# Causal attention's entry: first loads in the opening block, first projections in two banks, value rows in the heads' program

**Profiler page.** One profiled execution on the slowest core, in us unless ns is written; L12 is line 12 of the kernel. 1 busy time (PEld: TensorE's weight loads), 2 busy tenths in 40 slices (PEclk: granted clock), 3 DMA queues, 4 the chain that ended last, 5 costly groups with the idle time before them and its releaser, 6 DMA issues. The chain is left out here.

```text
span 1656.2 us, 36758 instructions
## 1 busy us (share of the span) xinstructions
PE 1459.3 (88%) x12580; PEld 927.0 (56%) x12580; DVE 1196.1 (72%) x3703; ACT 1123.4 (68%) x2689; POOL 449.3 (27%) x474
## 2 busy tenths in 40 slices
PE   4689899889899886589999999779999999999996
PEld 2256555556556554256777767645555555555564
DVE  4377777777777764578887888655778878868855
ACT  1167776667677673468888887637788877777842
POOL 0333333333333321455545555220000000000001
PEclk9599999999999997699999999987999999999998
DMA  1577778787787773211111111009999999999920
GB/s 42 155 191 195 188 189 190 183 194 192 183 196 183 186 179 129 71 36 28 29 22 29 32 28 24 11 15 299 313 322 317 293 307 312 299 301 301 316 86 26
DMA packets 154904, 272.97 MB, mean 165 GB/s; under 512 B 27920, under 2 KB 31200, under 8 KB 154592
## 3 DMA queue, kind: packets, MB, share of 16 engines
q1 hardware_dynamic: 154720, 270.63, 58.0%
HBM read 148.03 MB, written 112.98 MB: 158 GB/s over the span
## 5 line engine op out<-in xcount | busy, mean ns | idle before, releaser
L519 ACT ACTIVATE a_Pm<-a_Pm,a_nm 128x272 f32<-128x272 f32 (+3 forms) x512 | 266.7, 570 | 168.4 <-DVE a_nm L441 168.2
L441 DVE CUSTOM_DVE_ANT_0 a_Pm<-ps,a_mask 128x272 f32<-128x272 f32 (+3 forms) x512 | 237.7, 502 | 94.2 <-PE ps L358 91.5
L1773 ACT COPY r_BD<-ps 128x320 f32<-128x320 f32 x512 | 199.5, 429 | 91.1 <-PE ps L1626 49.3
L1900 DVE CUSTOM_DVE_ANT_0 r_Sx<-ps,r_Sx 128x512 f32<-128x512 f32 x256 | 176.7, 690 | 108.9 <-PE ps L1639 107.1
L1626 PE MATMUL ps<-r_R,r_qv 32*128 32x320 f32 x1024 | 233.1, 494 | 4.7 <-ACT r_BD L1773 3.4
L358 PE MATMUL ps<-a_Kst,a_Qst 128*128 128x272 f32 (+4 forms) x640 | 200.9, 410 | 17.3 <-DMA a_Kst<-bounce 16.9
L1639 PE MATMUL ps<-r_K,r_qu 32*128 32x256 f32 x1024 | 198.3, 433 | 3.4 <-DVE r_nb L1900 3.4
L358 PEld LDWEIGHTS ps<-a_Kst,a_Qst 128*128 128x128 f32 x640 | 113.6, 193 | 148.0 <-issue 62.5
L1780 ACT ACTIVATE r_Sx<-r_Sx,r_nb 128x512 f32<-128x512 f32 x256 | 187.8, 734 | 7.8 <-DVE r_nb L1900 7.8
L1909 DVE COPY r_PT<-ps 128x512 f32<-128x512 f32 x256 | 175.7, 687 | 4.3 <-PE ps L1649 3.5
L373 PE MATMUL ps<-m_ident,a_Pm 128*128 128x128 f32 x1280 | 170.0, 278 | 1.7 <-ACT a_Pm L519 1.2
(11 more groups left out here) (205 smaller groups left out, 2713.3 us busy)
## 6 DMA issues: line engine op xcount, KB each, us to landing
spill<-r_BD SPq DMA_DIRECT2D x256, 288.0 KB, 5.2
r_Sx<-spill SPq DMA_DIRECT2D x128, 512.0 KB, 5.6
a_Kst<-bounce SPq DMA_DIRECT2D x128, 264.0 KB, 5.0
a_Qst<-bounce SPq DMA_DIRECT2D x128, 256.0 KB, 4.6
bounce<-a_kh SPq DMA_DIRECT2D x32, 264.0 KB, 3.6
bounce<-a_kl SPq DMA_DIRECT2D x32, 264.0 KB, 4.2
bounce<-a_qh SPq DMA_DIRECT2D x32, 256.0 KB, 5.8
bounce<-a_ql SPq DMA_DIRECT2D x32, 256.0 KB, 6.1
```

Source lines behind the costliest of these rows:

```text
L441: nc.vector.tensor_tensor_reduce(out=Pm[:, u % 2, qt, 0:w], in0=S[:, S_of[qt]:S_of[qt] + w], in1=mask[:, N + AV - w:N + AV], scale=-SCALE, ...
L519: nc.scalar.activation(row, row, ACT.Exp, scale=-1.0, bias=nm[:, u % 2, qt:qt + 1]).then_inc(exp_done, 1)
L1773: nc.scalar.copy(BD[:, m % BUFS, j, HW * half:HW * half + HW], ps[:, BDB[k % 3], 0:HW]).then_inc(bd_ev, 1)
L1900: nc.vector.tensor_tensor_reduce(out=row, in0=ps[:, AC + n % 2, :], in1=row, scale=-SCALE, scalar=-BIG, op0=ALU.add, op1=ALU.min, accum_ou ...
```

**Old kernel.**

| | us |
|---|---|
| median of three runs | 1652.02 |
| the runs | 1649.31 to 1660.16 |
| the profiled execution's own time | 1658.03 |
| its span in the profile | 1656.2 |
| TensorE busy in the span | 1459.3 (88%) |
| VectorE busy | 1196.1 (72%) |
| ScalarE busy | 1123.4 (68%) |
| GpSimd busy | 449.3 (27%) |
| DMA queue 1, share of 16 engines | 58.0% |

**Computes.**

```python
x = L0_attn_resid                                # (4, 512, 128)
n = _layernorm(x, axis=-1)
q = einsum('bsm,hmd->bshd', n, W_Q) + b_Q        # 32 heads of 32
k = einsum('bsm,hmd->bshd', n, W_K) + b_K
v = einsum('bsm,hmd->bshd', n, W_V) + b_V        # 256 value columns, 8 a head
q, k = _apply_rotary(q, ...), _apply_rotary(k, ...)
k = concatenate([k, virtual_k]);  v = concatenate([v, virtual_v])   # 16 more keys
scores = einsum('bqhd,bkhd->bhqk', q, k) / sqrt(32)
mask = arange(528)[None, :] <= arange(512)[:, None] + 16
pattern = softmax(where(mask, scores, -inf))
z = einsum('bhqk,bkhr->bqhr', pattern, v_g)
x = x + _layernorm(einsum('bqhd,hdm->bqm', z, W_O))
```

**Change tried.**

- `tab` and `PT` are allocated in `causal_attention`; the last slot of `PT` holds `x0`, `wv` and `bv` until the loop first fills it.
- The first block's SyncE program loads W, bias and vk of group 0 and the table directly behind X, then wv, bv, own, mask and the virtual values. It waits for X alone; the semaphores of the loads outlive the block.
- The value rows leave the first block, on TensorE and VectorE. It ends when the transposes are copied.
- In the heads' block, step 0's projections go to banks `PJ` and `O` in turn, each waiting for the rotation two before it. Four projections come first, then value rows 0 to 7, four projections, value rows 8 to 15 and the four of the first keys. The value rows have three banks (`TB` to `TB + 2`). VectorE's program has the same order, and waits for mask, own and virtual values before the ones are set.
- SyncE's program begins with the stacks; `weights(1)` comes after stack 1 of step 0.
- The loop over units is unchanged.

```diff
+        tab = s.sb("tab", [P, 2, N])
+        PT = s.sb("PT", [P, 2 * GH, 10, P])
+        spare = PT[:, 2 * GH - 1]
+        x0 = spare[:, 0:B, :].rearrange("p b (h k) -> p b h k", k=32)
+        wv = spare[:, B:B + 2, :].rearrange("p j n -> p (j n)")
+        bv = spare[:, B + 2:B + 4, :].rearrange("p j n -> p (j n)")
+        w0, w1, tab_in, wv_in, m_in, vv_in = loads = s.sems("w0", "w1", "tab_in", "wv_in", "m_in", "vv_in")
...
-            x0 = s0.sb("x0", [P, B, GH, 32])
-            wv = s0.sb("wv", [P, AH * AR])
-            bv = s0.sb("bv", [P, AH * AR])
...
                     sp.dma_start(X[:], d["x"].rearrange("b (t p) d -> p (b t) d", p=P)).then_inc(x_in, 16)
-                    sp.dma_start(wv[:], d["a_wv"]).then_inc(w_in, 16)
-                    sp.dma_start(bv[:], d["a_bv"]).then_inc(w_in, 16)
+                    sp.dma_start(W[:, 0], d["a_w"][0]).then_inc(w0, 16)
+                    sp.dma_start(bias[:, 0], d["a_b"][0]).then_inc(w0, 16)
+                    sp.dma_start(vk[:, 0], d["a_vk"][0]).then_inc(w0, 16)
+                    sp.dma_start(tab[:], d["a_tab"]).then_inc(tab_in, 16)
+                    sp.dma_start(wv, d["a_wv"]).then_inc(wv_in, 16)
+                    sp.dma_start(bv, d["a_bv"]).then_inc(wv_in, 16)
+                    sp.dma_start(own[:], d["a_own"]).then_inc(m_in, 16)
                     sp.dma_start(mask[:], d["a_mask"]).then_inc(m_in, 16)
-                    sp.dma_start(own[:], d["a_own"]).then_inc(m_in, 16)
                     for b in range(B):
                         sp.dma_start(V[P - AV:P, b, NT - 1, :], d["a_vv"]).then_inc(vv_in, 16)
-                    sp.wait_ge(m_in, 32)
-                    sp.wait_ge(vv_in, 16 * B)
+                    sp.wait_ge(x_in, 16)
...
-                    v.wait_ge(w_in, 32)
-                    for n in range(TT + B):
-                        v.wait_ge(v_ready, n + 1)
-                        if n < TT:
-                            r = P - AV if n % NT == NT - 1 else P
-                            nc.vector.tensor_tensor(V[0:r, n // NT, n % NT, :], ps[0:r, 4 + n % 2, 0:AH * AR], bv[0:r],
-                                                    ALU.add).then_inc(v_done, 1)
...
-                    pe.wait_ge(w_in, 32)
-                    pe.wait_ge(xt_used, TT)
-                    pe.wait_ge(x0_done, B)
-                    for n in range(TT + B):
-                        if n >= 2:
-                            pe.wait_ge(v_done, n - 1 if n - 2 < TT else TT + GH * (n - 1 - TT))
-                        if n < TT:
-                            r = P - AV if n % NT == NT - 1 else P
-                            nc.tensor.matmul(ps[0:r, 4 + n % 2, 0:AH * AR], xnT[:, P * n + AV:P * n + AV + r], wv[:],
-                                             start=True, stop=True).then_inc(v_ready, 1)
-                        else:
...
-                            nc.scalar.copy(x0[:, t // NT, :, 0:AV], first).then_inc(x0_done, 1)
+                            nc.scalar.copy(x0[:, t // NT, :, 0:AV], first)
...
+    first_bank = lambda n: (PJ, O)[n % 2]
+    value_bank = lambda n: TB + n % 3
+    values_taken = lambda n: n + 1 if n < TT else TT + GH * (n + 1 - TT)
+    rows_of = lambda n: P - AV if n % NT == NT - 1 else P
...
-            weights(0)
-            sp.dma_start(tab[:], d["a_tab"]).then_inc(tab_in, 16)
-            weights(1)
             for m in range(4):
                 stack(0, m)
+                if m == 1:
+                    weights(1)
...
-                if k >= 1:
+                if st >= 1:
                     pe.wait_ge(stt_done, k)
+                elif k >= 2:
+                    pe.wait_ge(stt_done, k - 1)
                 if st % 2 == 0 and n == 0:
                     pe.wait_ge(w_in[buf(st)], loaded(st))
-                nc.tensor.matmul(ps[:, PJ, :], W[:, buf(st), n % 4, :], xnT[:, b * N:(b + 1) * N], start=True, stop=True)\
+                nc.tensor.matmul(ps[:, PJ if st else first_bank(n), :], W[:, buf(st), n % 4, :], xnT[:, b * N:(b + 1) * N], start=True, stop=True)\
                     .then_inc(pj_ready, 1)
+            def value_rows(n):
+                if n >= 3:
+                    pe.wait_ge(v_done, values_taken(n - 3))
+                out = ps[0:rows_of(n) if n < TT else P, value_bank(n), 0:AH * AR]
+                rows = xnT[:, P * n + AV:P * n + AV + rows_of(n)] if n < TT else x0[:, n - TT].rearrange("p h k -> p (h k)")
+                nc.tensor.matmul(out, rows, wv, start=True, stop=True).then_inc(v_ready, 1)
...
+            for n in range(4):
+                project(0, n)
+            pe.wait_ge(wv_in, 32)
             for n in range(8):
+                value_rows(n)
+            for n in range(4, 8):
                 project(0, n)
+            for n in range(8, TT + B):
+                value_rows(n)
             pe.wait_ge(ones_done, 4)
...
-                nc.vector.scalar_tensor_tensor(rot[:, n % 4, :], ps[:, PJ, :], bias[:, buf(st), n % 4:n % 4 + 1], tab[:, n % 2, :],
+                nc.vector.scalar_tensor_tensor(rot[:, n % 4, :], ps[:, PJ if st else first_bank(n), :], bias[:, buf(st), n % 4:n % 4 + 1], tab[:, n % 2, :],
...
+            def value_rows(n):
+                v.wait_ge(v_ready, n + 1)
+                if n < TT:
+                    r = rows_of(n)
+                    nc.vector.tensor_tensor(V[0:r, n // NT, n % NT, :], ps[0:r, value_bank(n), 0:AH * AR], bv[0:r], ALU.add)\
+                        .then_inc(v_done, 1)
+                    return
...
             v.wait_ge(tab_in, 16)
             v.wait_ge(w_in[0], 48)
+            for n in range(4):
+                rotate_half(0, n)
+            v.wait_ge(wv_in, 32)
             for n in range(8):
+                value_rows(n)
+            for n in range(4, 8):
                 rotate_half(0, n)
+            for n in range(8, TT + B):
+                value_rows(n)
             v.wait_ge(pad_done, 3)
+            v.wait_ge(m_in, 32)
+            v.wait_ge(vv_in, 16 * B)
+            v.wait_ge(v_done, values_taken(TT + B - 1))
...
-    clear(nc, [*names, *stk[0], *stk[1]])
+    clear(nc, [*names, *loads, *stk[0], *stk[1]])
```

More of the change, by code:

```diff
@@ L104, in causal_attention @@
             rstd = s0.sb("rstd", [P, TT])
-            names = (x_in, w_in, m_in, stats, stats_done, pow_done, xn_done, xt_done, xt_used, zeroed, vv_in, x0_done,
-                     v_ready, v_done) = s0.sems(
-                *"x_in w_in m_in stats stats_done pow_done xn_done xt_done xt_used zeroed vv_in x0_done v_ready v_done".split())
+            names = (x_in, stats, stats_done, pow_done, xn_done, xt_done, xt_used, zeroed) = s0.sems(
+                *"x_in stats stats_done pow_done xn_done xt_done xt_used zeroed".split())
             with nc.Block() as block:
@@ L187, in _, with attention_groups @@
                             first = ps[:, t % 4, 0:AV].rearrange("p (o k) -> p o k", o=1).to_broadcast([P, GH, AV])
-                            nc.scalar.copy(x0[:, t // NT, :, 0:AV], first).then_inc(x0_done, 1)
+                            nc.scalar.copy(x0[:, t // NT, :, 0:AV], first)
                         nc.scalar.copy(xnT[:, P * t:P * t + P], ps[:, t % 4, 0:P]).then_inc(xt_used, 1)
             clear(nc, names)
-        attention_groups(nc, s, zd, sd, ps, c, d, xnT, V, V0, own, W, bias, vk, mask)
-def attention_groups(nc, s, zd, sd, ps, c, d, xnT, V, V0, own, W, bias, vk, mask):
+        attention_groups(nc, s, zd, sd, ps, c, d, xnT, V, V0, own, W, bias, vk, mask, tab, PT, x0, wv, bv, loads)
+def attention_groups(nc, s, zd, sd, ps, c, d, xnT, V, V0, own, W, bias, vk, mask, tab, PT, x0, wv, bv, loads):
     STEPS = AG * B // NB
@@ L211, in attention_groups @@
     Pm = s.sb("Pm", [P, 2, NT, PITCH])
-    PT = s.sb("PT", [P, SLOTS, 10, P])
     P0 = s.sb("P0", [P, 2, NT, GH * 32])
@@ L217, in attention_groups @@
     zs = s.sb("zs", [P, 2, N])
-    tab = s.sb("tab", [P, 2, N])
     nm = s.sb("nm", [P, 2, NT])
-    names = (w0, w1, pj_ready, stt_done, added, hi_done, lo_done, s_ready, nm_ready, exp_done, t_done, evd, eva, pv_done,
-             tab_in, pad_done, ones_done, p0_done, p0_tr, p0_ev, vm_done, z_ready, z_ev, z0, z1, bounced) = s.sems(
-        *("w0 w1 pj_ready stt_done added hi_done lo_done s_ready nm_ready exp_done t_done evd eva pv_done "
-          "tab_in pad_done ones_done p0_done p0_tr p0_ev vm_done z_ready z_ev z0 z1 bounced").split())
+    w0, w1, tab_in, wv_in, m_in, vv_in = loads
+    names = (v_ready, v_done, pj_ready, stt_done, added, hi_done, lo_done, s_ready, nm_ready, exp_done, t_done, evd, eva, pv_done,
+             pad_done, ones_done, p0_done, p0_tr, p0_ev, vm_done, z_ready, z_ev, z0, z1, bounced) = s.sems(
+        *("v_ready v_done pj_ready stt_done added hi_done lo_done s_ready nm_ready exp_done t_done evd eva pv_done "
+          "pad_done ones_done p0_done p0_tr p0_ev vm_done z_ready z_ev z0 z1 bounced").split())
     w_in, z_out = (w0, w1), (z0, z1)
@@ L474, in outputs @@
```

(18 more changed lines are left out.)

12 lines of the change are left out of this document (1 added, 11 removed).

**Forecast.** Transfers set the entry behind a serial front, then run beside compute. The chain starts 20.3 us earlier and loses 0.8 to weights(1): 19.5 off the 1652.0 median gives 1632.5 us, range 1625 to 1644.

**After the run.** Change in run time: -1.1%.

| | before | changed |
|---|---|---|
| median, us | 1656.09 (4 runs) | 1642.24 (4 runs) |
| ratio, 95% interval | | 0.9889 (0.9852 to 0.9925) |
| profiled execution, span | 1656.2 | 1639.6 |
| first projection | 45.52 | 26.84 |
| Qst's first reads issued | 57.05 | 36.51 |

By the ratio of the runs the program became 1.1% faster, and the forecast was 1.2%. (The median of before has one more run in it, taken beside those of the changed kernel, than the one shown above.) The ratio is not the quotient of the two medians; that is 0.9916, or 13.9 us. The same kernel, measured again later with six runs, gave 0.9911 (0.9879 to 0.9943). The forecast was 1632.5 / 1652.0 = 0.9882, which both intervals hold; both exclude no change. In microseconds the measured median lies 9.7 above the forecast of 1632.5, inside its range of 1625 to 1644.

What follows compares the result with a forecast made beforehand.

Steps and rivals of the forecast that it cites:

- The seam and the loads: Start of the heads' block: first projection about 26.7; loads moved behind X cost X nothing, with 0.5 us as bound.
- First projections: Step 0, two banks in turn: second rotation ends at 31.3 against 51.57, 20.3 us earlier, bounds 19.7 to 21.8.
- From the second rotation to Kst: SyncE's transfers with the same instructions: Qst's reads at 36.8, low keys by about 38.5, Kst's reads at 45.2.
- The value rows: Between and behind step 0's projections: 0.54 us each with three banks, done at 51.1, before first scores at 52.7; no cost.
- The margin of 1.2 us: Heads' loop: unit 0 may start 1.2 us late before the transfers' chain feels it.
- weights(1): Second group's loads, moved into SyncE's chain behind Kst's reads: 0.8 us lost, bounds nothing to 1.5.
- The second block: Scores of the second block at 70.5 against 90.03, 19.5 us earlier, with 4 to 6 us of waiting.
- The rest follows rigidly: Program behind the second block's scores: it follows with the same 19.5 us lead, last block's scores near 601.
- A: Rival, chance 0.14: TensorE's clock stays low through the front; first scores at 60.5, gain 16.3 us, time 1635.7.
- B: Rival, chance 0.12: transfers' chain loses 2.9 us, from weights(1) in full and one write behind a read; gain 17.4, time 1634.6.
- C: Rival, chance 0.05: in the front the second bank brings nothing, only moved rows and loads count; gain 18.0 us, time 1634.
- D: Rival, chance 0.04: each of the 30 later blocks waits for Kst; at 1.25 us per block, slower at 1670.

Runs made afterwards that it cites:

- experiments with delays: Changed kernel with five or thirteen unneeded VectorE operations behind the value rows, 3.59 or 9.39 us; first scores unmoved to 0.2 us, or 5.5 us late.
- delay of 9.5 us: Changed kernel with thirteen unneeded VectorE operations behind the value rows, taking 9.39 us; scores 5.5 us late, transfers' chain still 20 us ahead of the kernel before.
- first pair: First profiles of the kernel before and the changed kernel, both unedited: spans 1656.2 and 1639.6 us, last block's scores at 620.52 and 600.53.
- second pair: Both kernels profiled once more, unchanged, on another occasion: Kst's first reads at 64.92 and 44.79, last at 610.4 and 585.92; later ratio of the changed kernel 0.9911.
- one-bank experiment: Changed kernel with all eight first projections in bank PJ, each waiting for the rotation before it; one run took 1634.40 us.

**Why the prediction was right, point by point.**

- *The seam and the loads.* Forecast 26.7 for the first projection, measured 26.84. X landed at 10.10 instead of 9.89, inside the 0.5 that I kept. The loads moved ahead were never waited for.
- *First projections.* Forecast 31.3 for the second rotation's end, measured about 31.05, 20.5 us earlier than before. The reading behind it, that the durations of the value rows and not the clock column tell where TensorE's clock rises, held; the rise came near 29, somewhat before the 29.7 to 30.5 that the prediction had reckoned.
- *From the second rotation to Kst.* Forecast 36.8 and 45.2, measured 36.51 and 45.10. The keys' low half ended at 37.96 (forecast 38.5) and was not late.
- *The value rows.* The term was mis-sized, without effect. I took 0.54 us each, half of a projection at full clock, for 51.1 at the end. With three banks VectorE took one each 0.42 and was ready at 48.0. The experiments with delays show that 3 us more here cost nothing.
- *The margin of 1.2 us.* This step was wrong. I let the transfers' chain fall back as soon as its data are later than SyncE's issue of the write. The delay of 9.5 us made the data 5.5 us late and cost nothing, because the write's landing is set by the queue ahead of it.
- *weights(1).* Forecast 0.8, measured 0.7 to 1.0 by the experiment.
- *The second block.* Forecast 70.5 with 4 to 6 us of waiting; measured 69.86 and 4.22. The lead there was 20.2 us where the sum said 19.5.
- *"The rest follows rigidly".* To the last block's scores it did in the first pair: forecast 601, measured 600.53. That they agree to 0.5 us is luck: in the second pair the two kernels' scores are 24.0 us apart there (617.81 and 593.79). Of the 20.0 us there, 19.4 were left at the relative layer's start (1115.0 against 1095.6) and 16.6 at the span's end. The other experiments say how far such a number carries. The stage behind the entry took 539 to 548 us (31 intervals from Kst's first issue to its last) in executions in which nothing of it was changed, and the layers at the end 537 to 548. A front gain of 20 therefore reads as 15 to 24 in a pair of executions, an estimate from these spreads. That the changed kernels' last layers are longer by some 4 us is suggested by three profiles against eleven whose ranges overlap, and no experiment isolates a cause. It stays open; it would account for the two ratios, 0.9889 and 0.9911, being above 0.988.
- *The whole program's time.* The quotients of the medians give gains of 13.9 and 15.8 us, the two intervals together 9 to 24 us. They hold the forecast's 19.5, but also A's 16.3, B's 17.4 and C's 18.0. So the time alone can't tell the forecast from these rivals, and that the ratio came within 0.1% of it is in part luck; the milestones of the front are what tells them apart.
- *The rivals.* A: the clock did rise in the changed kernel; with one bank it did not until the value rows, and even then the gain stayed, so A's price did not come as far as that run tests it. The rule from the Trainium skill (TensorE: Matmul & The Clock Gate, A second HAM failure mode), by which a kernel that cycles through PSUM banks has short idle times in which the clock falls again and again, does not describe this front: two and three banks in turn left no idle time (8.00 of 8.00 us busy from 30 to 38) and the clock stayed up, and it was the single bank with its pauses that kept it down. B: the insertion cost at most 1.0, and from the first Qst reads to the second block the lead fell by 0.4 (20.54 to 20.17), not by 2.9. C: with one bank the front is 1.4 us later (forecast 1.5). D: between 80 and 580 us TensorE waited nine times for Kst, 3.9 us in all, the longest 1.1. That one just passes the limit of 1 us that the prediction had set as a sign, but D needed such a wait in every block.

**What to carry to other kernels.**

Find the first transfer that the slowest chain needs and count everything that stands before it; work that the chain does not need (here sixteen value rows) belongs behind, even if its own consumers then start no sooner. Here a start of compute that was 5.5 us late cost nothing, because the write it delayed would have stood behind a backlog; so price a delay at the transfer's landing and not at its issue. Transfers and compute run within 2 to 3% of each other here, and the gain at the entry survived to the end of the stage, but a pair of executions shows it only to some 5 us.

**What was not expected of the hardware.**

- A write of 0.25 MB to DRAM came back after 2.06 us when the DMA engines' busy share had fallen to 0.41, and after 6.01 behind 1 MB of reads. Issuing it 4.2 us later changed its landing by 0.24 us.
- TensorE's clock rose within 7.55 us of dense 512-column matmuls and fell again during transposes in which TensorE was busy for 4.54 of 6.50 us. Behind only four such transposes it held, and a 512-column projection took 1.02 us instead of 2.08.
- Pauses kept TensorE's clock from rising but did not bring it down: one bank, with 2.08 us of matmul and 0.84 of pause, stayed at the lower clock; the same bank with some 1.1 us of matmul and 0.84 of pause stayed at the higher one for 7 us (one-bank experiment).
- VectorE took the value rows (128x256 elements) at one each 0.42 us with three banks, against one each 0.61 with two, with the same matmuls.
